# Graph attention with edge masks: compares moved to ScalarE, one head without a lower mask, a different first transfer and last statistics

## What was changed

VectorE has no compare left (`DVE_SHARE` is all zero), ScalarE makes all four columns of each block. For head 1 (units 1 and 5) VectorE makes no lower mask: the edges themselves are the second weights, and the upper mask is multiplied with upper features and negated lower features side by side (130 columns); GpSimd makes the negated copy. `a_cols` comes in one transfer, the first of SyncE's queue, and VectorE copies it into place. The second half's last statistics are taken in two parts (heads 0 to 2, then head 3), and some statistics of units 6 and 7 and their square roots change places. The wait for the stores moves out of the first pass to the end of the second.

```diff
-DVE_SHARE = [(0, 0, 0, 0)] + [(0, 1, 0, 1)] * 7
+DVE_SHARE = [(0, 0, 0, 0)] * 8
+WHOLE_HEADS = (1,)
...
 # sync
+            sp.dma_start(aa[:], a_cols.rearrange("i e g s -> (i e) g s")).then_inc(a_in, 16)
             for j in range(2):
                 sp.dma_start(xT[:, j], x_cols[j]).then_inc(x_in[j], 16)
...
-            sp.wait_ge(y_out, 16 * 4)
 # gpsimd
-            pool.wait_ge(ac_clear, 1)
-            for i in range(2):
-                pool.dma_start(ac[i * HO:(i + 1) * HO, :, 2 * i:2 * i + 2], a_cols[i]).then_inc(a_in, 16)
...
-                    operands(h, 1, 8 * g, 8).then_inc(x_prep, 1)
+                    last = operands(h, 1, 8 * g, 8)
+                    if h in WHOLE_HEADS:
+                        chain(last)
+                        ts = slice(8 * g, 8 * g + 8)
+                        last = G.tensor_scalar(Xh[h][:, ts].rearrange("p t (s j e) -> p t s j e", s=2, j=2)[:, :, :, 1],
+                                               Xw[h][:, ts].rearrange("p t (s e) -> p t s e", s=2), -1.0, 0.0, ALU.mult, ALU.add)
+                    last.then_inc(x_prep, 1)
 # scalar
-                    if (n, q) == (7, 1):
+                    if (n, q) == (7, 0):
                         head_deviation(1, 0)
-            head_deviation(1, 2)
+                    if (n, q) == (7, 2):
+                        head_deviation(1, 2)
 # tensor
-            pe.wait_ge(a_in, 32)
+            pe.wait_ge(ac_set, 2)
...
+                        if h in WHOLE_HEADS:
+                            edges, w = Mt[:, n // H, q, t * P:(t + 1) * P, c], Xw[h][:, 4 * q + c]
+                            nc.tensor.matmul(to[:, 0:2 * E1], upper, v[:, 0:2 * E1], start=first, stop=False, skip_group_check=True)
+                            nc.tensor.matmul(to[:, 0:2 * E1], upper, v[:, 2 * E1:4 * E1], start=False, stop=False,
+                                             skip_group_check=True)
+                            nc.tensor.matmul(to[:, E1:2 * E1], edges, w[:, 0:E1], start=False, stop=False, skip_group_check=True)
+                            last = nc.tensor.matmul(to[:, E1:2 * E1], edges, w[:, E1:2 * E1], start=False,
+                                                    stop=(q == Q - 1 and c == 3), skip_group_check=True)
+                            continue
 # vector: masks
-                V.tensor_tensor(mask_words(Gm, k), u, edge_words(m), ALU.bitwise_and)
+                last = V.tensor_tensor(mask_words(Gm, k), u, edge_words(m), ALU.bitwise_and)
+                if n % H in WHOLE_HEADS:
+                    last.then_inc(gl_done, 1)
+                    return
 # vector: start
+            dve.wait_ge(a_in, 16)
+            for i in range(2):
+                rows = slice(i * HO, (i + 1) * HO)
+                V.tensor_copy(ac[rows, :, 2 * i:2 * i + 2], aa[rows]).then_inc(ac_set, 1)
 # vector: units 1 to 7
+                if n == 7:
+                    head_factors(1, 0)
+                    dve.wait_ge(res, 2)
+                    out_stats(0, 0, HT, 0, slice(0, D))
+                    out_variance(0, HT, 1, mv, var2, 1)
                 compare(n, 1)
                 masks(n, 1)
...
                 if n == 6:
+                    head_stats(1, 0)
                     head_factors(0, 2)
...
-                if n == 6:
-                    head_stats(1, 0)
                 if n == 7:
-                    head_factors(1, 0)
-                    dve.wait_ge(res, 2)
-                    out_stats(0, 0, HT, mv, var2, 1)
+                    head_factors(1, 2)
                 compare(n, 3)
                 masks(n, 3)
 # vector: tail
-            head_factors(1, 2)
             out_factors(0, 0, HT, mv, rs2, std2, 1)
+            dve.wait_ge(res, 4)
+            out_stats(1, 0, HT, 0, slice(0, h * HO))
...
-                dve.wait_ge(res, 4)
-                out_stats(1, t0, nt, mvt, vart, g + 1)
+                out_stats(1, t0, nt, 1, slice(h * HO, D))
+                out_variance(t0, nt, 2, mvt, vart, g + 1)
                 out_factors(1, t0, nt, mvt, rst, stdt, g + 1)
...
 # second pass, sync: outside the flagged part
+            sp.wait_ge(stored, FIRST_STORES)
             sp.nop()
```

More of the change, by code:

```diff
@@ L44 @@
 OUT_STEPS = 4
+FIRST_STORES = 16 * 4
 class Steps:
@@ L69, in adj_resnorm, with fast_pass @@
 def adj_resnorm(nc, x, adj, x_cols, adj_cols, w, w_rows, w_cols, a_cols, a_src, a_dst, bias, gamma, beta, out):
[L71 to L76, removed]
+    with nc.sbuf_tensor("flag", [1, 1], I32) as flag, nc.semaphore("y_out") as stored:
+        fast_pass(nc, flag, stored, x, x_cols, adj_cols, w_rows, w_cols, a_cols, bias, gamma, beta, out)
+        general_pass(nc, flag, stored, x, adj, w, a_src, a_dst, bias, gamma, beta, out)
+def fast_pass(nc, flag, y_out, x, x_cols, adj_cols, w_rows, w_cols, a_cols, bias, gamma, beta, out):
     _, N, D = x.shape
@@ L109, in fast_pass @@
         Xh = [sb(f"Xh{i}", [P, TILES, 4 * E1], F16) for i in range(H)]
+        Xw = {h: sb(f"Xw{h}", [P, TILES, 2 * E1], F16) for h in WHOLE_HEADS}
         sB = sb("sB", [P, H, HALF])
@@ L117, in fast_pass @@
         wc = sb("wc", [P, H // 2, D])
+        aa = sb("aa", [P, H // 2, 2])
         ac = sb("ac", [P, H // 2, 4])
@@ L143, in fast_pass @@
         rs1 = sb("rs1", [P, 4, HT * 2])
-        st2 = sb("st2", [P, HT, 6])
+        st2 = sb("st2", [P, HT, 12])
         mv = sb("mv", [P, HT, 2])
@@ L176, in fast_pass @@
         xr_in = [sem(f"xr_in{i}") for i in range(HALVES)]
-        y_out = sem("y_out")
         made = sem("made")
         dset = sem("dset")
-        ac_clear = sem("ac_clear")
+        ones_set = sem("ones_set")
+        ac_set = sem("ac_set")
         ws_full = sem("ws_full")
@@ L313, in operands @@
                 t = Tt[:, 0:nt]
-                hi = Xh[h][:, ts, 2 * E1 * j:2 * E1 * j + E1]
-                lo = Xh[h][:, ts, 2 * E1 * j + E1:2 * E1 * (j + 1)]
+                if h not in WHOLE_HEADS:
+                    hi, lo = Xh[h][:, ts, 2 * E1 * j:2 * E1 * j + E1], Xh[h][:, ts, 2 * E1 * j + E1:2 * E1 * (j + 1)]
+                elif j == 0:
+                    hi, lo = Xh[h][:, ts, 0:E1], Xh[h][:, ts, 2 * E1:3 * E1]
+                else:
+                    hi, lo = Xw[h][:, ts, 0:E1], Xw[h][:, ts, E1:2 * E1]
                 factors = Bx[:, j, h, ts].unsqueeze(2).to_broadcast([P, nt, E1])
@@ L442, in _ @@
         def _(pe):
-            pe.wait_ge(ac_clear, 1)
+            pe.wait_ge(ones_set, 1)
             for _ in range(WARM_BEATS):
@@ L674, in head_factors, with out_stats, out_variance @@
                 V.reciprocal(rs1[:, index, 0:k], rs1[:, index, 0:k]).then_inc(ln1, 1)
-            def out_stats(half, t0, nt, m, var_sem, value):
+            def out_stats(half, t0, nt, i, cols):
                 for t in range(t0, t0 + nt):
-                    last = V.bn_stats(st2[:, t, :], xr[:, half * HT + t, :])
+                    last = V.bn_stats(st2[:, t, 6 * i:6 * i + 6], xr[:, half * HT + t, cols])
                 chain(last)
+            def out_variance(t0, nt, parts, m, var_sem, value):
                 for t in range(t0, t0 + nt):
-                    last = V.bn_aggr(m[:, t, :], st2[:, t, :])
+                    last = V.bn_aggr(m[:, t, :], st2[:, t, 0:6 * parts])
                 last.then_inc(var_sem, 1)
@@ L731, in edge_guard @@
                 V.tensor_tensor(guard[:, 0:1], guard[:, 0:1], guard[:, 3:4], ALU.max).then_inc(flag_in, 1)
-            V.memset(ones[:], 1.0)
-            V.memset(ac[:], 0.0).then_inc(ac_clear, 1)
+            V.memset(ones[:], 1.0).then_inc(ones_set, 1)
+            V.memset(ac[:], 0.0)
             V.memset(viol[:], 0.0)
@@ L870, in _, with general_pass @@
             V.tensor_copy(flag[:], acc[0:1, 0, 0:1]).then_inc(flag_set, 1)
-def general_pass(nc, flag, x, adj, w, a_src, a_dst, bias, gamma, beta, out):
+def general_pass(nc, flag, stored, x, adj, w, a_src, a_dst, bias, gamma, beta, out):
     NB, N, D = x.shape
@@ L1019, in _ @@
             with pool.If(pool.value_load(flag[0:1, 0:1]) != 0):
+                pool.wait_ge(stored, FIRST_STORES)
                 nc.gpsimd.memset(ident[:], 0.0)
@@ L1040, in _ @@
             with act.If(act.value_load(flag[0:1, 0:1]) != 0):
+                act.wait_ge(stored, FIRST_STORES)
                 def unit(u, h, r):
@@ L1054, in _ @@
             with pe.If(pe.value_load(flag[0:1, 0:1]) != 0):
+                pe.wait_ge(stored, FIRST_STORES)
                 pe.sem_inc(x_turned, 1)
@@ L1110, in _ @@
             with dve.If(dve.value_load(flag[0:1, 0:1]) != 0):
+                dve.wait_ge(stored, FIRST_STORES)
                 for s in (h_taken, w_done, adj_taken):
```

## The program it belongs to

```python
h = jnp.einsum('bnd,hde->bhne', x, W)                   # x (8, 2048, 256), W (4, 256, 64)
e_src, e_dst = (jnp.einsum('bhne,hte->bhtn', h, a) for a in (a_src, a_dst))
weight = 0
for t in range(5):                                      # the adjacency holds 0 and 1 only
    weight += (adj == t + 1)[:, None] * (e_src[:, :, t, :, None] + e_dst[:, :, t, None, :])
weight = leaky_relu(weight, 0.01)
attention = softmax(where(adj[:, None] == 0, -1e9, weight), axis=-1)
out = relu(einsum('bhij,bhje->bhie', attention, h) + bias) + h
out = layernorm(out, eps=1e-6) * gamma + beta           # over the 64 features of each head
return layernorm(x + concat_heads(out), eps=1e-5)       # over all 256
```

## The kernel as it stood

| | |
|---|---|
| median of 3 runs | 261.56 us (260.07 to 262.49) |
| profiled execution: its time, its span | 262.15 us, 260.4 us (slowest core; the others 252.3 to 256.7) |
| PE busy | 193.3 us (74%), x4370 |
| DVE busy | 210.8 us (81%), x385 |
| ACT busy | 167.6 us (64%), x157 |
| POOL busy | 131.6 us (51%), x112 |
| chain that ended last, by engine | DVE 35%, PE 4%, issue 4% |

### Its profile

The page is one execution under the profiler, slowest core; times in us unless marked ns, Lnnn a source line. Parts: engine busy times, 40 slices in busy tenths (PEclk is TensorE's granted clock), DMA queues, the critical chain, the costliest instruction groups (busy, mean ns, idle before and its releaser), DMA issues. The chain is left out here.

```text
span 260.4 us, 9575 instructions; the slowest of 8 cores (252.3 to 260.4 us)
## 1 busy us (share of the span) xinstructions
PE 193.3 (74%) x4370; PEld 182.3 (70%) x4370; DVE 210.8 (81%) x385; ACT 167.6 (64%) x157; POOL 131.6 (51%) x112
## 2 busy tenths in 40 slices
PE   8499979776577999965995993999996199755000
PEld 8349856776577999965995993999996199754000
DVE  0021578999976999999999999999999979968870
ACT  4327829999986297862997993799990950032400
POOL 3050005888999999999950495000029600796000
PEclk9866899977977999979797998699999769967555
DMA  7899999999994200020002000000000000004111
GB/s 184 221 81 77 78 86 93 86 122 152 232 162 120 93 5 3 6 79 3 3 5 82 5 3 3 3 3 5 3 5 3 1 3 5 3 0 164 57 65 49
DMA packets 7886, 15.28 MB, mean 59 GB/s; under 512 B 544, under 2 KB 5408, under 8 KB 7840
## 3 DMA queue, kind: packets, MB, share of 16 engines
q0 software_dynamic: 1216, 4.20, 19.7%
q1 hardware_dynamic: 6480, 10.16, 14.1%
q10 hardware_dynamic: 144, 0.26, 0.4%
HBM read 25.04 MB, written 2.16 MB: 104 GB/s over the span
## 5 line engine op out<-in xcount | busy, mean ns | idle before, releaser
L534 PE MATMUL acc<-Xh,Gm 128*128 128x65 f16 x1024 | 150.7, 202 | 28.9 <-DVE Lm L615 25.8
L394 ACT ACTIVATE Us<-sB,dpos 128x1024 fp8e4<-128x1024 f32 x114 | 150.7, 1442 | 31.3 <-DVE Lm L615 25.0
L536 PE MATMUL acc<-Xh,Lm 128*128 128x65 f16 x1024 | 150.6, 202 | 5.8 <-issue 5.7
L535 PE MATMUL acc<-Xh,Gm 128*128 128x65 f16 x1024 | 150.6, 203 | 3.1 <-issue 3.1
L538 PE MATMUL acc<-Xh,Lm 128*128 128x65 f16 x1024 | 150.5, 203 | 0.0
L534 PEld LDWEIGHTS acc<-Xh,Gm 128*128 128x128 fp8e4 x1024 | 106.6, 104 | 30.4 <-DVE Lm L615 27.3
L536 PEld LDWEIGHTS acc<-Xh,Lm 128*128 128x128 fp8e4 x1024 | 106.7, 104 | 5.7 <-issue 5.7
L538 PEld LDWEIGHTS acc<-Xh,Lm 128*128 128x128 fp8e4 x1024 | 106.3, 104 | 3.5 <-issue 3.5
L535 PEld LDWEIGHTS acc<-Xh,Gm 128*128 128x128 fp8e4 x1024 | 105.9, 103 | 0.1
L615 DVE SCALAR_TENSOR_TENSOR Lm<-Us,Mt 128x1024 uint32<-128x1024 uint32 x32 | 52.5, 1642 | 0.0
L614 DVE TENSOR_TENSOR Gm<-Us,Mt 128x1024 uint32<-128x1024 uint32 x32 | 48.4, 1513 | 0.6
(11 more groups left out here) (119 smaller groups left out, 196.0 us busy)
## 6 DMA issues: line engine op xcount, KB each, us to landing
Mt<-adj_cols POOLq DMA_DIRECT2D x8, 512.0 KB, 23.2
sB<-score_rows SPq DMA_DIRECT2D x6, 512.0 KB, 9.6
xT<-x_cols SPq DMA_DIRECT2D x4, 512.0 KB, 8.7
xT<-x SPq DMA_DIRECT2D x2, 1024.0 KB, 30.5
out<-xT SPq DMA_DIRECT2D x1, 1024.0 KB, 4.5
out<-xT SPq DMA_DIRECT2D x1, 512.0 KB, 3.0
out<-xT SPq DMA_DIRECT2D x2, 256.0 KB, 2.2
wc<-w_cols ACTq DMA_DIRECT2D x1, 256.0 KB, 4.6
```

The costliest lines, as they stand in the source:

```text
L394: last = nc.scalar.activation(Us[q][:, :, c], sB[:, h, :], ACT.Relu, bias=dpos[:, h, 4 * q + c:4 * q + c + 1], scale=BIG, saturate=False)
L534: nc.tensor.matmul(to[:, 0:E1], upper, v[:, 0:E1], start=first, stop=False, skip_group_check=True)
L535: nc.tensor.matmul(to[:, 0:E1], upper, v[:, E1:2 * E1], start=False, stop=False, skip_group_check=True)
L536: nc.tensor.matmul(to[:, E1:2 * E1], lower, v[:, 2 * E1:3 * E1], start=False, stop=False, skip_group_check=True)
```

## Expected

VectorE was taken to set the end from unit 1 to the tail, TensorE second. Its 28.7 us, less 11 and a 3 us wait, left 14.5; with tail 1.5 and stores 1, 17 us off: 244.5 us, range 238.5 to 251.

## Measured

The kernel now needs 1.2% less time.

| | before | changed | changed, second time |
|---|---|---|---|
| median | 261.17 us (260.07 to 262.49, 8 runs) | 258.16 us (256.9 to 259.7, 8 runs) | 256.35 us (254.33 to 258.0, 4 runs) |
| ratio to before, 95% interval | | 0.9883 [0.9848, 0.9919] | 0.9814 [0.9719, 0.9909] |
| profiled span, slowest core | 260.4 us | 257.9 us | 256.0 us |

The change is faster by 1 to 2%, 3.0 us in the first measurement, not by 17. In the first eight executions 34 of 64 core records have a granted clock near 0.80, and those cores end 4 us later than the others (means 255.5 and 251.5 us), so part of what is missing there is that clock. The second measurement has two such cores of 32, both in its 257.8 us execution; its other three took 254.3, 254.9 and 258.0 us.

The account below looks back on a forecast made before the run.

Parts of the forecast that it names:

- the give-back: Units 0, 1 and 5: 11 us taken off VectorE's 28.7 us saving, as unit 1 ends no earlier and unit 5 becomes TensorE's.
- The moved statistics: Unit 7: ScalarE's last four compares now stand behind the square root, where VectorE waits about 3 us.
- ScalarE: ScalarE gets 14 more compares at 1442 ns, 20 us more, which fits in its 31.3 us of idle time.
- The tail: Tail: statistics of 64 instead of 256 columns twice, 1.40 us each before; about 1.5 us come out.
- The stores: End of the kernel: awaiting the stores last may give 1 us.
- The start: Start: earlier a_cols shortens it, but nothing is counted, since unit 0's sums end late for other reasons.
- The strongest way to slower: TensorE runs units 1 and 5 at half clock, 18 us more each, ending near 275 us; slower overall had chance 0.04.

## Review

### Why the prediction was wrong

Forecast were 244.5 us, 238.5 to 251, measured 258.2 and again 256.4 us. The direction held; the size didn't.

**The main cause of the small gain** is TensorE, in unit 5 above all. The change doubles the columns of half of head 1's matmuls, and in unit 5 TensorE sets the pace: from the moment at which VectorE takes unit 4's sums out of PSUM to that at which it takes unit 5's, the mean of the cores went from 16.2 to 21.9 us (21.1 on cores near full clock), although VectorE was busy for only 12 of 21 us around there, where it had been busy for 20. With the two upper matmuls cut back to 65 columns alone (the kernel then leaves out a subtraction in head 1), this stretch took 16.7 us and the kernel 249.0 us, 7.3 us under the changed kernel's 256.4 and 5.3 us under its fastest execution. So the work taken from VectorE (its busy time fell by 35.9 us, 210.8 to 174.9) came back almost whole as idle time of VectorE.

**The step that failed** is the allowance for this: the prediction took 28.7 us off VectorE and gave back 11 us, because unit 1 would end no earlier and unit 5 would become TensorE's. The mechanism was the right one, and its price per unit, put at 8 us, measured 5.9 us (four matmuls in 0.174 instead of 0.128 us). What was mis-sized is the give-back. By the take of unit 5 eleven compares and eight lower masks were gone, 25.4 us at the mean prices of the forecast, so that 14 us should have been left after the 11; measured were 0.3 us, and in the second measurement 1.2 us. Nearly all of the 25.4 us was given back. By the take of unit 4 nine compares and seven lower masks were gone, 21.5 us at the mean prices of the forecast (9 x 1.115 + 7 x 1.642), and 6.0 us were left: the take of unit 2 was only 0.4 us earlier (127.1 to 126.7 us), so units 0 to 2 kept nearly all of theirs (from the take of unit 0 to that of unit 1 TensorE waited for no mask before or after: it was busy for 20.2 and then 26.9 us and stood still waiting for its own program for 4.5 and 5.0 us), and the mean prices were too high for what is saved later, where a lower mask that ran beside nothing had taken 1.22 us and a compare 0.84. Unit 5 on its own then took 5.7 of the 6.0 us. TensorE's row gives the bound that the prediction lacked: from the take of unit 0 to that of unit 5 TensorE waited for masks for only 12.2 us before, and no faster VectorE could win more there. The change took these waits down to 3.1 us, and TensorE's busy time rose by 10.4 us (93.2 to 103.6; by 8.7 us on the cores near full clock). The error was to count a saving on one engine in full and to subtract the other engine's new load once, instead of asking in each unit which of the two ends last: in unit 5 VectorE's saving is worth nothing at all, and TensorE's columns are paid in addition. (Two small slips of the sums: 28.7 less 11 and 3 is 14.7 and not 14.5 us, and two times 18 us on 244.5 us would be 280.5 and not 275.)

**The moved statistics** weren't priced apart from one wait. The wait was right: the last four compares stand behind the square root of unit 7, and VectorE waits 3.43 us for them, forecast at 3. ScalarE, then VectorE, core 6 of the changed kernel:

```profile
222.68 0.30 ACT L412 ACTIVATE rs<-lnV,epsH 128x8 f32<-128x8 f32 x1 [15.08 <-DVE lnV L692]
222.89 5.46 ACT L405 ACTIVATE Us<-sB,dpos 128x1024 fp8e4<-128x1024 f32 x4
```

```profile
228.46 1.23 DVE L635 TENSOR_TENSOR Gm<-Us,Mt 128x1024 uint32<-128x1024 uint32 x1 [3.43 <-ACT Us L405]
```

Not seen was the stretch ahead of it: the statistics of the first half now stand behind GpSimd's head norm, and VectorE waits 3.33 us for it. From the take of unit 5 to that of unit 6 it took 28.7 instead of 24.4 us. With these statistics put back in their old places alone, that stretch took 22.4 us and the kernel 251.8 us; since the old places cost 3 us later, the net of the moved statistics is a loss of 3.2 us. It lies in the waits: in all that way VectorE was busy about as long with the moved statistics as without (45.3 and 45.7 us), but idle for 7.6 to 7.8 instead of 4.0 us. Six of the eight masks between the takes of units 5 and 6 run beside GpSimd at 2.1 to 2.3 us instead of three of eight, but small operations of the head statistics are as much faster. The Trainium skill, page "GPSIMD Engine Reference", section "1. Specifications", says that GpSimd shares its SBUF interfaces with VectorE, with contention for instructions of two SBUF inputs; the masks have two, and the trace agrees, 2.1 us beside GpSimd against 1.2 us alone.

**ScalarE** fits, as forecast: with VectorE's 14 compares put back the kernel took 259.8 us, 3.4 us more than the changed kernel. **The tail** gives about what was said: 7.4 us instead of 8.4 us from the first half to the second, and 9.0 instead of 9.7 us from there to the end of VectorE's last instruction. **The stores** awaited last give about 1.2 us: the slowest core's last VectorE instruction is 7.5 us ahead of its end before and 6.3 us after. **The start** brought what was counted, little: scores are spread 6 us earlier, but unit 0's sums are taken only 2.1 us earlier, and unit 1's 5.1 us later. What of this the earlier first transfer did wasn't tried alone.

**Not priced at all** was the granted clock. In the first timed executions of the change about half of the core records were near 0.80, and these cores ended 4.0 us after the others. It goes some way to explain why the first measurement is at 258.2 us; of three later executions without such cores two took 254.3 and 254.9 us, but the third 258.0. What brings it on isn't settled here. It isn't the whole of what is missing: with the wide matmuls and the moved statistics both taken back the kernel took 248.4 us, inside the forecast range, but still 12.3 and not 17 us under the kernel before.

**The strongest way to slower**, units 1 and 5 at half clock, didn't come: from the take of unit 4 to that of unit 5 the granted clock was 1.00 on four cores and 0.91 to 0.95 on the other four. From the take of unit 0 to that of unit 1 it was 0.83 in the mean of the cores, against 0.93 before.

### What to carry to other kernels

Work that is taken from one engine is worth only what the next engine leaves over, unit by unit: write down for each unit the time of every engine, and where another engine is already full, count the saving as zero and that engine's new work in full. The time for which the next engine waits for the work that is to get faster, here 12.2 us over five units, is the most that can be won. A mask saved by wider matmuls is a trade between two engines, and here it was made in a unit where the paying one had nothing left. Before statistics are moved earlier, look whether the engine that makes their input will be done by then: here VectorE stood waiting 3.3 us for GpSimd's norm and about 3 us for ScalarE's compares.

### What the runs showed of the hardware

A whole stretch can have a mean granted clock between the levels of 1.2 and 2.4 GHz while TensorE is busy without a pause, here on core 6 of the changed kernel (stretch and its length, busy us of PE, PEld, DVE, ACT and POOL with their instructions, granted clock, DMA share, GB/s):

```profile
110.00:130.00 20.00, 20.00 (x587) 20.00 (x585) 19.00 (x39) 13.49 (x11) 11.01 (x8) 0.81 0.08 29
```

At 0.81 a matmul of 65 columns took 34.1 ns (20.00 / 587), at 1.00 on core 2 in the same stretch 32.1 ns (20.00 / 624), 6% more. Every stretch of 10 us from 100 to 170 us on core 6 shows 0.81. In the twelve timed executions of the changed kernel such cores come in pairs of neighbours (0 and 1, 2 and 3, 4 and 5, 6 and 7), 18 pairs in all and no core alone, while the other pair of the die can be at 0.88 to 0.92.

TensorE also stops with no releaser in the profile ("issue") while the transfers of the first 90 us are running, and hardly ever afterwards; VectorE meanwhile waits for a small constant behind the same transfers. Waits of the changed kernel, core 6 (total us, times, longest):

```profile
PE acc L549 <- issue: 8.3, 1, 8.3
...
DVE rd L661 <- DMA betaB<-beta: 6.8, 1, 6.8
...
PE acc L557 <- issue: 3.6, 2, 2.5
```

Such stops sum to 14.8 us in the changed kernel on core 6 (8.3, 3.6 and 2.9) and to 8.8 us before (5.7 and 3.1); in the mean of the cores they are no longer than before (11.5 and 12.3 us).

What TensorE waits for can be read from the times of the DMA packets. In the eight kernels' profiles, all cores, TensorE stops 283 times for more than 0.8 us in this way between 50 and 100 us. All 283 stops lie at the same seven places of the program, 127 or 128 matmuls apart, whatever the width of the matmuls, and 278 of them end 1.1 to 1.6 us after a packet of 16 KB has landed in queue q8, whose kind the page gives as "instruction". On core 6 of the changed kernel such packets land at 57.2, 65.8, 73.0 and 87.7 us, and the stops end at 58.6, 67.3, 74.3 and 89.1. So in these stops TensorE waits for its own program, which comes late while the DMA engines are busy (a share of 0.99 to 1.01 on core 2 of the changed kernel from 60 to 90 us). From 100 us on the packets land every 4 to 7 us there, and no kernel has such a stop. This is why narrower matmuls didn't bring unit 1 forward: TensorE reached the same places earlier and stopped there for longer, 8.5 instead of 4.0 us. No run here takes the stops away, so what they cost the whole kernel stays open.
